# 64-wide attention: next maxima first, transfers shared by SyncE, GpSimd and ScalarE, and all four products with values behind the first tile's scores

### Which function is being tuned?

```python
kh = (k @ w_k + b_k).reshape(B, Sk, N_HEAD, D_K).transpose(0, 2, 1, 3)
vh = (v @ w_v + b_v).reshape(B, Sk, N_HEAD, D_V).transpose(0, 2, 1, 3)
scores = jnp.einsum('bhqd,bhkd->bhqk', qh / temp, kh)
attn = jax.nn.softmax(scores, axis=-1)
out = jnp.einsum('bhqk,bhkd->bhqd', attn, vh)
out = out.transpose(0, 2, 1, 3).reshape(B, Sq, N_HEAD * D_V)
out = out @ w_o + b_o
mu = jnp.mean(out, axis=-1, keepdims=True)
var = jnp.var(out, axis=-1, keepdims=True)
out = (out - mu) * jax.lax.rsqrt(var + LN_EPS) * ln_g + ln_b
```

### What was edited?

VectorE's order in a tile becomes: maxima of tile n + 2, inverse sums, `keep` (t = 1), `values` (t = 2), `take_key` (t = 3 instead of the end of t = 2), and then the turn. Of the twelve transfers of each half group GpSimd issues two, ahead of its copies, and SyncE ten; in the very last half group ScalarE issues six of SyncE's. TensorE multiplies all four key tiles with the values behind the scores of t = 0. The output tiles of a finished batch are read one tile earlier, the first two together.

```diff
+        pool_moved = [c.software_sem(f"{tag}p_pool_moved{half}") for half in range(2)]
+        by_pool = ((0, 1), (1, 0))
+        by_act = ((0, 2), (0, 3), (1, 2), (1, 3), (2, 0), (2, 1))
...
         def wait_moved(eng, k):
             g, half = divmod(k, 2)
-            eng.wait_ge(moved[g % 2][half], 16 * MOVES * (g // 2 + 1))
+            eng.wait_ge(moved[g % 2][half], 16 * (MOVES - len(by_pool)) * (g // 2 + 1))
+            eng.wait_ge(pool_moved[half], 16 * len(by_pool) * (g + 1))
             eng.wait_ge(stayed, QB * (k + 1))
...
                         if t == 0:
-                            for kt in range(TB - 1):
+                            for kt in range(TB):
                                 weigh(g - 2, kt)
-                        elif t == 1:
-                            weigh(g - 2, TB - 1)
-                        else:
+                        elif t >= 2:
                             put_out(g - 2, 2 * t - 4)
                             put_out(g - 2, 2 * t - 3)
...
-                            if i != kb:
+                            last_by_act = k == 2 * G - 1 and (i, kb) in by_act
+                            if i != kb and (i, kb) not in by_pool and not last_by_act:
                                 sp.dma_start(turned_rows(i, k, kb), block_rows(i, k, kb)
                                              ).then_inc(moved[k // 2 % 2][k % 2], 16)
...
                     wait_turned(pool, k)
+                    for i, kb in by_pool:
+                        pool.dma_start(turned_rows(i, k, kb), block_rows(i, k, kb)).then_inc(pool_moved[k % 2], 16)
...
+                wait_turned(act, 2 * G - 1)
+                for i, kb in by_act:
+                    act.dma_start(turned_rows(i, 2 * G - 1, kb), block_rows(i, 2 * G - 1, kb)
+                                  ).then_inc(moved[(G - 1) % 2][1], 16)
                 inverse_spread(B - 1)
...
                 for n in range(U + 2 * TB):
                     g, t = divmod(n, TB)
+                    if n + 2 < U:
+                        maxima(n + 2)
                     if n + 1 < U:
                         inverse(n + 1)
+                    if t == 1 and g >= 2:
+                        keep(g - 2)
                     if t == 2 and value_at(g) is not None:
                         values(value_at(g), aux)
-                    if n + 2 < U:
-                        maxima(n + 2)
+                    if t == 3 and key_at(g) is not None:
+                        take_key(g + 2)
                     if n < U:
                         turn(n)
-                    if t == 2 and key_at(g) is not None:
-                        take_key(g + 2)
-                    if t == 1 and g >= 2:
-                        keep(g - 2)
-                    b, r = divmod(n - 2 * TB, HP * TB)
-                    if b >= 1 and r < TB:
-                        out_tile((b - 1) * TB + r, out[:, r, :])
+                    b, r = divmod(n - 2 * TB + 1, HP * TB)
+                    if 1 <= b < B and r < 3:
+                        for t_out in ((0, 1), (2,), (3,))[r]:
+                            out_tile((b - 1) * TB + t_out, out[:, t_out, :])
```

### Where does the old version spend its time?

One profiled execution on the slowest core, in us unless ns is written; L12 is line 12 of the kernel. 1 busy time (PEld: TensorE's weight loads), 2 busy tenths in 40 slices (PEclk: granted clock), 3 DMA queues, 4 the chain that ended last, 5 costly groups with the idle time before them and its releaser, 6 DMA issues. The chain is left out here.

```text
span 3057.3 us, 42417 instructions
## 1 busy us (share of the span) xinstructions
PE 2619.8 (86%) x13706; PEld 1425.3 (47%) x13804; DVE 1934.4 (63%) x4645; ACT 1739.1 (57%) x2858; POOL 1013.1 (33%) x1215
## 2 busy tenths in 40 slices
PE   7899979959999985677799899999868888888887
PEld 4233348933333332234233458998624444444552
DVE  6777661157777875224688630111789999999963
ACT  3566521137666773111477533332269999999953
POOL 4100020033222331111200040000568888888840
PEclk9899989979999997887799999999969999999998
DMA  5211145624444443993222266997420000100011
GB/s 172 59 49 55 45 179 206 244 79 102 102 95 95 101 95 99 419 422 140 81 61 60 66 246 236 347 344 267 139 73 22 16 24 22 29 22 18 18 31 45
DMA packets 198699, 376.17 MB, mean 123 GB/s; under 512 B 41680, under 2 KB 140752, under 8 KB 175312
## 3 DMA queue, kind: packets, MB, share of 16 engines
q1 hardware_dynamic: 183248, 348.28, 35.0%
q0 software_dynamic: 4608, 12.59, 1.3%
q10 hardware_dynamic: 10624, 12.58, 1.2%
HBM read 273.71 MB, written 49.15 MB: 106 GB/s over the span
## 5 line engine op out<-in xcount | busy, mean ns | idle before, releaser
L3261 DVE TENSOR_TENSOR_SCAN L3x_behind<-L3x_first_exp,L3x_beside_scan 128x513 f32<-128x513 f32 x256 | 309.4, 1209 | 0.0
L3141 POOL TENSOR_TENSOR L3x_fade<-L3x_behind,L3x_apart 128x1024 f32<-128x1024 f32 x128 | 280.5, 2191 | 71.0 <-DVE L3x_behind L3261 47.5
L1380 POOL COPY L1x_probs_T<-L1x_probs_blocks 32x512 f32<-32x512 f32 x256 | 157.3, 614 | 352.7 <-DVE L1x_probs_blocks L1463 340.8
L1394 ACT ACTIVATE L1x_probs<-L1x_scores,L1x_neg_max 128x512 f32<-128x512 f32 x256 | 173.7, 683 | 133.8 <-DVE L1x_neg_max L1450 133.3
L3179 ACT ACTIVATE L3x_first_exp<-L3x_scores,L3x_nm 128x512 f32<-128x512 f32 x256 | 226.1, 883 | 9.8 <-DVE L3x_nm L3253 9.7
L3207 ACT ACTIVATE L3x_probs_T<-L3x_probs_tp 128x512 f32<-128x512 f32 x256 | 202.3, 791 | 13.0 <-PE L3x_probs_tp L3069 12.8
L813 DVE CUSTOM_DVE_ANT_0 L0x_masked_scores<-L0x_s,L0x_mask_q 128x512 f32<-128x512 f32 x256 | 167.0, 685 | 60.7 <-issue 54.0
L1727 ACT ACTIVATE L2f_hiddenT<-L2f_hidden_ps,L2f_b1s 128x128 f32<-128x128 f32 x312 | 97.8, 364 | 184.2 <-PE L2f_hidden_ps L1662 184.0
L3187 ACT ACTIVATE L3x_fade<-L3x_fade,L3x_rl 128x512 f32<-128x512 f32 x256 | 197.8, 934 | 0.0
L1450 DVE TENSOR_REDUCE L1x_neg_max<-L1x_scores 128x2 f32<-128x1024 f32 x128 | 155.8, 1218 | 64.3 <-PE L1x_scores L1301 64.3
L808 DVE TENSOR_REDUCE L2x_neg_max<-L2x_s 128x1 f32<-128x512 f32 x256 | 164.7, 686 | 43.2 <-PE L2x_s L704 43.0
(11 more groups left out here) (547 smaller groups left out, 5994.7 us busy)
## 6 DMA issues: line engine op xcount, KB each, us to landing
L1x_probs_T<-L1x_probs_blocks SPq DMA_DIRECT2D x768, 64.0 KB, 2.0
L2f_w1s<-in_L_w SPq DMA_DIRECT2D x39, 1024.0 KB, 7.8
L2f_w2s<-in_L_w SPq DMA_DIRECT2D x39, 1024.0 KB, 6.2
L1f_w1s<-in_L_w SPq DMA_DIRECT2D x32, 1024.0 KB, 18.4
L1f_w2s<-in_L_w SPq DMA_DIRECT2D x32, 1024.0 KB, 12.2
L0f_w1s<-in_L_w SPq DMA_DIRECT2D x16, 1024.0 KB, 6.2
L0f_w2s<-in_L_w SPq DMA_DIRECT2D x16, 1024.0 KB, 5.2
L0x_q_stack<-L0x_q_parts SPq DMA_DIRECT2D x96, 64.0 KB, 2.6
```

What stands on the lines that cost most here:

```text
L1394: nc.scalar.activation(p[:, n % 3, h, :], s[:, n % 2, h, :], ACT.Exp, bias=nmax[:, n % 4, h:h + 1], accum_out=den[:, n % 4, h:h + 1]).then ...
L3141: nc.gpsimd.tensor_tensor(fz[:, f:f + 2, :], bs[:, fb:fb + 2, 0:S], w, ALU.mult).then_inc(y_done, 1)
L3261: nc.vector.tensor_tensor_scan(bs[:, f, :], ex[:, t, :], beside[:, 0:1].to_broadcast([P, S + 1]), 0.0, ALU.add, ALU.bypass).then_inc(f_don ...
```

### How long did it take before?

| what | value |
|---|---|
| time, median of 3 runs (lowest, highest) | 3064.7 us (3063.34, 3066.4) |
| the profiled execution: its time, its span | 3059.11 us, 3057.3 us |
| mean granted TensorE clock, share of full speed | 0.933 |
| busy shares of the span: TensorE, VectorE, ScalarE, GpSimd | 86%, 63%, 57%, 33% |
| first and last product for scores of this attention | begin at 667.5 and 1168.8 us |
| first and last issue of a transfer of the turned blocks | 678.2 and 1192.0 us |
| TensorE busy in 820 to 880, 880 to 940, 940 to 1000 and 1000 to 1060 us | 55.31, 58.82, 56.21, 58.82 of 60 us |
| VectorE takes the values out of `aux` | 24 times, median 668 ns |
| VectorE takes the keys out of `aux` | 26 times, median 750 ns |
| issue of one transfer of turned blocks on SyncE | 768 times, median 591 ns |

### What did the forecast say?

The prediction took TensorE, working almost without a gap, as the bound, SyncE close behind. Its terms, 31 + 24 + 5 - 9 - 11 - 5 = +35 us, taken as +32 for overlap, gave 3097 us, between 3072 and 3113.

### Did it help?

The edit cost 0.69% of the run time.

The changed kernel takes 3083.01 us, median of three runs (3082.58 to 3087.28), against 3064.7 us. The ratio is 1.0069, 95% interval [1.0054, 1.0084]: slower by 16.5 to 25.7 us. The two profiled executions lie at opposite ends of their groups (3059.11 and 3087.28 us), so their spans, 3057.3 and 3085.4 us, differ by more, 28.1 us.

A forecast was written before the change was run, and what follows sets the result against it.

The forecast's parts named there:

- The stall's size: At t = 3 with keys, the projection bank is free 3.17 us after scores begin, wanted at 2.03: about 1.2 us.
- 31 us for the keys: Tile t = 3: keys taken behind the maxima stall TensorE about 1.2 us, 26 times; 31 us lost.
- 24 us for the values: Tile t = 2: values moved behind the maxima stall 1.1 us wherever keys follow, 22 times; 24 us lost.
- 5 us for the shorter tile t = 1: Moving the fourth product shortens t = 1, making VectorE with the copy slightly longer: 32 times 0.15, 5 us lost.
- the strongest way to the other side: VectorE far ahead or SyncE's old lag so dear that stalls hide, only gains stay: about 3040 us; faster 0.11.
- the gain from SyncE's lag: SyncE falls from 24 to 20 issues a group and no longer lags; gains at the end and in small waits.
- 9 us at the end of the attention: TensorE's 7.37 us wait for the last transfers, and its lower pace behind it: 9 us gained.
- 5 us of small waits behind late turns: Small waits behind late turns go as SyncE stops lagging: about 5 us gained.
- the waits at the batch borders: Waits for output tiles at the batch borders go: 10.9 us gained, entered as 11 in the sum.
- 3 for waits that overlap: Some waits overlap, so the sum of +35 us was taken as +32 us.

### Why was the prediction right, and where its sum was off?

**The main cause.** The changed kernel is slower because VectorE empties the bank `aux`, which the projections of keys, values and queries share, behind the maxima of a tile instead of ahead of them. The maxima wait for scores that TensorE has just begun, and TensorE, having put out two small products, waits for the bank: 1.2 us in every tile t = 3 with keys (26) and in t = 2 with values and keys (22). With nothing but the maxima put back behind the inverse sums and the takings, the changed kernel took 3021.54 us instead of some 3082 us on the same scale (before: 3060.6 us). With nothing but that order changed in the old kernel, it took 3107.91 us. Both ways the sign follows the order. With the keys alone taken early again it took 3051.03 us, and TensorE's waits for them, 24.6 us, were gone.

**The stall's size** had been worked out as 3.17 us from the start of the scores to the free bank, against 2.03 us before. The trace after shows the next projection at exactly 3.17 us (883.08 to 886.25).

**The cost of both** was forecast as 31 us for the keys and 24 us for the values, and 5 us for the shorter tile t = 1. Measured were some 31 us for the keys and 29.5 us for the values together with the inverse sums, so the sum of 60 us held, but partly by luck. The values were sized too low: they cost 1.19 us in a full group (one with keys and values to make), 26 us in 22 groups, and the rest at the batch borders. The 5 us for t = 1 had no ground: VectorE did not become the longer engine there (with the order put back it stood idle for 1.74 us in the tile t = 1 that was read). The tiles t = 0 and t = 1, which now hold the fourth product in t = 0, take 7.62 us together where they took 3.79 + 3.99 = 7.78 us, and with the order put back a full group takes 15.29 us against 15.44 us before. By an estimate from these (22 times 0.15 us) that term should have been some -3 us.

**That the stalls would hide** was the strongest way to the other side. They did not: in a group with keys and values TensorE had no gap to hide them in (15.44 us without one, 881.23 to 896.68 us before). Its idle time before, 1.2 to 4.7 us in each 60 us between 820 and 1060 us, lay mainly at the batch borders.

**The step that was mis-sized** is the gain from SyncE's lag. The prediction took 9 us at the end of the attention and 5 us of small waits behind late turns, 14 us. With the order put back and all transfers given to SyncE again the kernel took 3049.31 us, against 3021.54 us with the sharing: 27.8 us. By the traces of these two kernels about 10 us of it are at the end, as forecast, and 16.8 us lie between the first and the last scores, where 5 us were forecast. These 16.8 us are not a price of every group. SyncE needs at least 15.2 us for its 24 issues (24 times 0.65 us are 15.6 us, and not the 16 us that were reckoned), so in the full groups of 15.29 us it keeps up. It falls behind where TensorE's groups are shorter, in the first (13.57 and 13.82 us with sharing) and the last of the attention (14.31 us), and it carries the delay into the groups that follow and to the batch borders. The 5 us of small waits were too few for that: in the trace before, VectorE stood idle 32.3 us in front of its turns for blocks not yet moved, and 48.9 us in the kernel with the order put back and all transfers on SyncE, against 5.8 us with the sharing.

**The rest of the change** is what stays when the order and the sharing are both undone: 3060.6 to 3049.3 us, 11.3 us, where 11 us were forecast for the waits at the batch borders. It holds the output tiles read earlier, the fourth product moved and the values' product copied out ahead of the turn, and no run takes these apart. The traces speak for the output tiles: the three longest groups, at the batch borders, took 22.25, 21.08 and 20.35 us before and 17.88, 16.56 and 14.86 us in that kernel, 14.4 us less, and some of that is lost again in other groups.

So the sum reads +60 - 28 - 11 = +21 us. These are steps of one chain of kernels, so that they add up to the measured difference (21 us by the ratio, 18.3 us by the first medians) is no further proof. The forecast was +32 us, a sum of 35 less 3 for waits that overlap; the 14 us by which the lag was undersized make the difference.

**The parts don't simply add.** The late order costs 60 us in a kernel with shared transfers and 47 us in one where SyncE issues all, since part of the lag then hides behind the stalls. By the same token, with the late order in place, the sharing and the rest together are worth 3107.9 - 3081.7 = 26 us and not 39 us.

A rule of the Trainium skill bears on the sharing: "Trainium Kernel Development and Optimization", section Key Constraints, says that transfers issued from several engines run on the same 16 DMA engines, and that this saves only the issue time of the sequencer. The traces agree: the median from issue to landing of SyncE's transfers is 2.0 us before and after, and the DMA engines are 36 to 50% busy in the stretches of 60 us from 700 to 1120 us of the kernels with and without sharing. What was won is issue time on a queue that rested for only 18.8 us in 503 us.

### What carries over to other kernels?

Where one bank serves several products in turn, its emptying belongs ahead of any work that waits for a later product of the same engine: in the idle time in front of that wait it is free, and behind it the whole wait is added to the producer's path. An in-order engine that begins its list with the newest dependency makes everything behind it wait too, even work that has long been ready. And a queue that issues without a pause is a limit like a busy engine: compare its issues times their length with the length of the rounds, and with the shortest of them too. Here it kept up in the rounds of 15.29 us and fell behind in those of 13.6 to 14.3 us, and a wait read in one full round would have shown little of it.

### What did the runs show of the hardware?

- Issuing a transfer of 64 KB took GpSimd a median of 496 ns, SyncE 591 ns (0.63 to 0.65 us from one to the next when it didn't rest) and ScalarE 618 ns. GpSimd's own copies kept their pace with the transfers added: 607 ns against 609 ns.
- Waits of about 1 us, two in each group of 17.74 us, did not lower TensorE's granted clock: it stood at 1.00, the level of 2.4 GHz, in each stretch of 60 us from 940 to 1180 us of the changed kernel. At the attention's end, with SyncE issuing all transfers, TensorE waited 9.47 us, and the sixteen matmul instructions that take 3.65 us took 5.90 us; the granted clock from 1180 to 1190 us of that kernel was 0.53, close to the level of 1.2 GHz. A late transfer at a stage's end can thus cost twice: its own wait and slower products behind it. The length of that wait alone doesn't tell: behind 2.54 us in the changed kernel the same instructions took 5.35 us, behind 2.19 us with the order put back 3.65 us.
